# Moving the rounding of the next expert weights from turn steps 4 to 7 to turn steps 8 to 11

### What is the reference?

```python
gate_v = top2_gates(sigmoid(x @ sel_v_w.T)); gate_o = top2_gates(sigmoid(x @ sel_o_w.T))
q = einsum('bsd,hpd->bhsp', x, q_w);  k = einsum('bsd,hpd->bhsp', x, k_w)
xv = einsum('bsd,hedp->bshep', x, v_w)
v = einsum('bshep,bshe->bhsp', xv, gate_v)
att = softmax(einsum('bhqp,bhkp->bhqk', q, k) * SCALE)
ctx = einsum('bhqk,bhkp->bqhp', att, v)
out = einsum('bshep,hepd->bsd', ctx[:, :, :, None, :] * gate_o[..., None], o_w)
```

### What was edited?

Turn steps behind which ScalarE rounds the four pieces of the next weights: 4 to 7 before, 8 to 11 after, in both passes of a head. The rounding of the next query and key weights was behind step 10 and is behind step 13.

```diff
-        ROUND_FROM = 4
+        ROUND_FROM = 8
...
-                            if u == ROUND_FROM + PC + 2 and b == 1 and h < H - 1:
+                            if u == ROUND_FROM + PC + 1 and b == 1 and h < H - 1:
                                 round_qk(h + 1)
```

### What does the profiler show before the change?

How to read it: one execution, slowest core, us unless ns; L and a number is a source line. 1 busy time by engine, 2 the same in 40 slices (tenths; PEclk the granted TensorE clock), 3 DMA queues, 4 the chain that set the end, 5 groups by cost and what they waited for, 6 DMA issues and landing times. The chain is left out here.

```text
span 1408.6 us, 19895 instructions
## 1 busy us (share of the span) xinstructions
PE 1306.7 (93%) x6922; PEld 1086.2 (77%) x6922; DVE 987.0 (70%) x2013; ACT 677.1 (48%) x1353; POOL 752.4 (53%) x631
## 2 busy tenths in 40 slices
PE   8149999999999999999999999999999898968898
PEld 7138888888888888888888888878888786756788
DVE  4867676767677777767676767686768575769852
ACT  4005463636464645454555545454546453435442
POOL 3400414323566667576757685767576888843300
PEclk9669999999999999999999999999999999987899
DMA  6133011322554456354726372637263965020000
GB/s 182 53 95 92 29 40 53 90 83 70 141 135 98 108 132 171 62 134 106 191 42 168 73 195 38 176 64 200 32 174 71 267 99 90 5 71 1 16 16 30
DMA packets 166373, 137.14 MB, mean 97 GB/s; under 512 B 12644, under 2 KB 161412, under 8 KB 166276
## 3 DMA queue, kind: packets, MB, share of 16 engines
q1 hardware_dynamic: 126852, 91.81, 21.3%
q0 software_dynamic: 39424, 44.07, 17.7%
HBM read 74.98 MB, written 60.82 MB: 96 GB/s over the span
## 5 line engine op out<-in xcount | busy, mean ns | idle before, releaser
L908 POOL DMA_INDIRECT acc<-out_sorted,slot x224 | 347.0, 1549 | 66.4 <-issue 64.4
L1354 DVE SCALAR_TENSOR_TENSOR part_v<-pair,gates_v,part_v 128x128 f32<-128x128 f32 x768 | 216.7, 343 | 137.6 <-ACT part_v L1198 137.6
L894 POOL DMA_INDIRECT ctx_sorted<-rows,slot x224 | 218.0, 973 | 151.9 <-DVE rows L1416 86.4
L1380 DVE TENSOR_TENSOR attnT_lo<-turn,attnT_hi 128x512 fp32r<-128x512 f32 x256 | 174.3, 688 | 61.8 <-ACT attnT_hi L1222 61.5
L1198 ACT ACTIVATE part_v<-pair,gates_v 128x128 f32<-128x128 f32 x256 | 81.8, 364 | 275.2 <-PE pair L988 275.2
L1222 ACT ACTIVATE attnT_hi<-turn 128x512 fp32r<-128x512 f32 x256 | 151.6, 599 | 79.3 <-PE turn L1032 76.9
L988 PE MATMUL pair<-wv_lo,yT_hi 128*128 128x512 f32 x512 | 162.3, 398 | 0.0
L988 PE MATMUL pair<-wv_hi,yT_hi 128*128 128x512 f32 x512 | 161.9, 397 | 0.0
L1032 PEld LDWEIGHTS turn<-ident,attn 128*128 128x128 f32 x1024 | 124.4, 140 | 47.7 <-DVE attnT_lo L1380 20.0
L988 PE MATMUL pair<-wv_hi,yT_lo 128*128 128x512 f32 x512 | 161.0, 395 | 0.0
L1032 PE MATMUL turn<-ident,attn 128*128 128x128 f32 x1024 | 152.3, 274 | 7.5 <-DVE attnT_lo L1380 6.6
(11 more groups left out here) (290 smaller groups left out, 2940.5 us busy)
## 6 DMA issues: line engine op xcount, KB each, us to landing
out_sorted<-attn SPq DMA_DIRECT2D x70, 512.0 KB
sorted_ctx<-ctx_sorted SPq DMA_DIRECT2D x70, 256.0 KB
raw<-in_L_ffn_v_w_dram SPq DMA_DIRECT2D x16, 512.0 KB, 5.5
raw<-in_L_ffn_o_w_dram SPq DMA_DIRECT2D x8, 1024.0 KB
ctx_sorted<-zeros SPq DMA_DIRECT2D x2, 2560.0 KB, 13.0
ctx_sorted<-rows,slot POOLq DMA_INDIRECT x224
acc<-out_sorted,slot POOLq DMA_INDIRECT x224, 3.9
acc<-in_x_dram SPq DMA_DIRECT2D x4, 512.0 KB, 5.9
```

What stands on the lines that cost most here:

```text
L894: nc.gpsimd.indirect_dma_start(out=ctx_sorted[h % 2], out_offset=bass.IndirectOffsetOnAxis(ap=slot[:, s, h, b * TB + t:b * TB + t + 1], ax ...
L908: nc.gpsimd.indirect_dma_start(out=acc[:, n, :], out_offset=None, in_=out_sorted[h % 2], in_offset=bass.IndirectOffsetOnAxis(ap=slot[:, s, ...
L1354: ins = nc.vector.scalar_tensor_tensor(out=part_v[:, n % RING, j, :], in0=value_banks(t)[:, e * P:(e + 1) * P], scalar=gates_v[:, n, h, e: ...
L1380: nc.vector.tensor_tensor(attnT_lo[:, u % PT, :], bank_of(turn, n), f32(attnT_hi[:, u % PT, :]), ALU.subtract).then_inc(turn_done, 1)
```

### What were the times without the change?

| | |
|---|---|
| median of 3 runs | 1410.91 us (1409.57 to 1411.92) |
| profiled execution | 1410.4 us, span 1408.6 us, mean granted clock 0.962 |
| TensorE busy | 1306.7 us, 93% |
| VectorE busy | 987.0 us, 70% |
| ScalarE busy | 677.1 us, 48% |
| GpSimd busy | 752.4 us, 53% |
| weight loads of the turn's transposes, waiting for VectorE's attnT_lo | 20.0 us in 29 waits |

### What was expected?

It took TensorE to set the pace: 0.8 us saved per pass against 0.9 to 1.0 paid, plus 1 to 2 us over 13 passes, less 0.8 in the first head, giving 1411.5 us, range 1404 to 1421.

### Did it help?

Run time stayed within half a per cent, up by 0.31%.

The changed kernel takes 1414.63 us (median of 7 runs, 1413.80 to 1415.33) where the kernel before takes 1410.11 us in the same measurement (1408.26 to 1411.92): a ratio of 1.0031, with a 95% interval of 1.0019 to 1.0043. It is 4.5 us slower. The profiled execution has a span of 1412.6 us, against 1408.6 before; TensorE is busy for 1312.1 us, GpSimd for 753.7, and the granted clock is 0.961.

The account below looks back on a forecast made before the run.

Parts of the forecast that it names:

- the cost of one pass: Turn steps of a pass: 0.8 us saved in each of 14 passes, about 0.9 to 1.0 us paid again.
- two stand-stills per pass: Reciprocal and gate_rows each wait for their own GpSimd instruction: another 1.3 us in 13 passes, about 1426 us; slower overall 0.30.
- a late load of sorted tokens: Third sorted load, now behind later weight loads, comes late for the mixes: other way to about 1426 us; slower overall 0.30.
- The saving: Steps 4 to 7: VectorE keeps up once GpSimd's subtract moves away, 0.8 us in each of 14 passes, 11 us in all.
- the second val_lo: Behind step 8's rounding: GpSimd's 5.27 us begin ahead of this small subtract, which grows from 0.28 to about 1.2 us.
- gate_rows would wait: In steps 8 to 12: gate_rows (0.17 us) reads two SBUF tiles and would wait for GpSimd's second instruction.
- step 12 would be 0.9 us late: Turned tile 10, behind the waiting VectorE work, comes back 0.9 us late for step 12.
- The two terms: Per pass, about 0.9 to 1.0 us paid against 0.8 saved: near zero, plus 1 to 2 us over 13 passes.
- the first head: Its pass sorts nothing, so its saving of 0.8 us is taken off the total.
- If gate_rows did not wait: In steps 8 to 12: only 0.4 us per pass is paid and the kernel gains about 5 us.

### Why was the prediction near in its passes and missed the last head?

**The cause of the loss.** The forecast was a change of about zero, 1411.5 us with a range of 1404 to 1421; the kernel took 1414.63 us, 4.5 us or 0.31% more than before. In the 16 turn steps (0 to 15) of a pass, TensorE transposes pieces of attn and VectorE makes the low half of each. In between, VectorE makes val_lo, the low half of a piece of the values, and gate_rows, the gates divided by the softmax sums. ScalarE rounds the next weights behind four of the steps, and GpSimd subtracts them. The cause of the loss is one pass of the 14 in which this rounding moved, the pass of the last head for batch 0. GpSimd's queue has hardly any slack from there to the end of the attention layer (no idle time above 0.38 us in the kernel before and 0.31 after): head 6's low output weights, 40 gathers, the last head's low halves, 16 gathers, the merges of the output tiles. The merges started between 113.1 and 113.6 us behind the first subtract in the kernel before, in the changed one, with that pass put back and with it moved alone. A rounding four steps later starts this chain 3.6 us later and the merges 3.95 us later. With that pass alone put back to steps 4 to 7, the changed kernel took 1409.21 us, ratio 0.9992 to the kernel before (0.9983 to 1.0002). With that pass alone moved in the kernel before, it took 1414.19 us, ratio 1.0028 (1.0018 to 1.0039).

**The step that failed.** The prediction multiplied the cost of one pass by 13 or 14 and took TensorE's steps as the pace everywhere. It treated GpSimd only as the one that holds VectorE up, and never asked which work stood behind the moved subtract in GpSimd's own queue. Neither the sum nor the named ways to a slower time (two stand-stills per pass, or a late load of sorted tokens) held this term, about 4 us. That the time still lay within the range is luck: the range was made from other terms. What was to be read beforehand is ScalarE's wait of 10.47 us for GpSimd's merges in the output phase, and a GpSimd timeline without an idle time above 0.38 us from 1083 to 1196 us. That its busy share over the whole span is only 53% says nothing about that stage.

**What was saved in steps 4 to 7.** The prediction read there that a VectorE subtract of two SBUF tiles stands still for 1.14 us instead of 0.28 while GpSimd subtracts, and that moving GpSimd's work away restores the pace. It does: that val_lo took 0.28 us again and step 7 followed step 6 by 1.12 us, for 1.68 before. The saving was put at 0.8 us per pass. From step 4 to 15 a pass of the kernel before takes 14.62 us. With the changed rounding and both the value split and the gates out of GpSimd's way it takes 13.70 (459.61 to 473.31), so 0.92 was being lost.

**What is paid in steps 8 to 12.** The prediction said that the second val_lo would grow to 1.2 us, that gate_rows would wait, and that step 12 would be 0.9 us late, 0.9 to 1.0 us per pass in all. val_lo took 1.28 us and gate_rows 0.44 for 0.17, but step 12 was only 0.45 late: gate_rows fell near the end of a GpSimd instruction and waited 0.27 us of it. Step 11 was late by 0.31 and step 13 by 0.07, so the pass took 14.55 us against the free 13.70, 0.85 lost. That this total comes near the forecast 0.9 to 1.0 is in part luck, as half of the delay at step 12 didn't come and the rest stood at other steps. The two terms nearly cancel, as forecast. The 13 passes ahead of the last head together took 0.6 us less than before (883.8 us for 884.4). The forecast was 1 to 2 us more, less 0.8 in the first head, whose pass sorts nothing and was to pay nothing. It did pay: its step 11 came 0.7 us late, behind a val_lo of 1.27 us, and the pass took 13.64 us from step 4 to 15 for 13.75, a gain of 0.1. With the last head's pass put back, the kernel's median was 1.3 us below the kernel before, with an interval that includes no change.

**The rivals that were named.** A reciprocal and gate_rows waiting for one GpSimd instruction each did not happen: the reciprocal, which reads one SBUF tile, took 0.19 us in the midst of GpSimd's subtract. (The time given for this case, about 1426 us, should by its own 1.3 us in 13 passes have been 1428.) If gate_rows did not wait, the prediction had a gain of 5 us. It did wait. With the second val_lo alone moved ahead of GpSimd's subtract, and the last head's pass put back, gate_rows waited 1.01 us and the kernel took 1408.45 us. With gate_rows moved behind step 15 as well it took 1399.01 us, ratio 0.9921 (0.9905 to 0.9938), while ScalarE's work in steps 8 to 11 stayed where it was. So the slip of each pass was VectorE standing still, and not ScalarE's load. The late sorted load came, but small: TensorE's waits for sorted groups in the last head went from 4.1 to 5.5 us in all. They end ahead of the wait for GpSimd's merges, and with the pass put back they were still 4.6 us while the loss was gone.

**The tempting wrong cause.** In the changed kernel's last pass TensorE waits 4.47 us for a turned tile where it waited 1.25 before, and 4.5 us was lost. That the two numbers are alike is chance. The last turn step of that pass came 6.7 us later than before, but the next stage began only 3.8 us later, because the output tiles wait for GpSimd's merges anyway, 10.47 us before and 7.73 in the changed kernel. With the last head's low halves computed one batch of gathers earlier the 4.5 us wait vanished, 2.3 us came at the scores, and the kernel still took 1413.85 us, ratio 1.0027 (1.0017 to 1.0037). The 1.8 us that TensorE was earlier came back as 1.7 us of longer waiting in the output phase.

The Trainium skill's page "SBUF — State Buffer", section "Who interferes with whom", says that a VectorE instruction with two SBUF inputs contends with a GpSimd instruction that reads SBUF, and that one with at most one SBUF input, outside the two-port performance modes, does not. The traces agree: while GpSimd subtracted weights in the 14 passes, val_lo took up to 1.30 us for 0.28 and gate_rows up to 1.19 for 0.17, and the reciprocal stayed at 0.19.

### What carries over to other kernels?

When an instruction of an in-order queue is moved later, look at what stands behind it in the queue of each engine that waits for it, stage by stage: one pass whose GpSimd work had no slack behind it outweighed 13 where it had. A short VectorE instruction on two SBUF tiles can wait for the end of a GpSimd subtract that it falls into, up to 1.0 us of the 1.29 here and 5 us where four stood in a row, so place every such instruction outside. Clearing one of two moved the wait (0.8 us less, within the spread of the runs); clearing both gave 10 us. When a wait as long as the loss appears in the trace, check whether another engine sets the end behind it before calling it the cause.

### What was not expected of the hardware?

In the 14 passes with moved rounding, before and after, a small VectorE subtract (0.28 us alone) got through at the end of one of GpSimd's four subtracts, 1.14 to 1.30 us in all. In the last pass of the changed kernel it stood still for all that was left of the four, 5.27 us (1166.32 to 1171.59, where GpSimd's four end at 1171.43), and a larger one (0.7 us alone) for 5.93 us in the run with the low halves moved. In the last pass of four other kernels it ended likewise 0.15 to 0.17 us behind the last of the four: it took 2.04 us in the kernel before, 4.33 with the last head's pass alone moved, 1.20 with it put back and 1.19 with the second val_lo moved as well. The same page of the Trainium skill, in the section "SBUF: two separate sides", has the port pair that VectorE and GpSimd share held "for the whole instruction". The usual passes agree with that; in the last pass VectorE did not get in between the instructions either, and there the measurement decides. What differs is that in the last pass ScalarE had rounded all four pieces long before (the last at 1149.45, the subtracts begin at 1165.92), so that GpSimd had nothing to wait for between them; that this is the reason was not tried.

After the 4.47 us wait the granted clock fell. Over 30 us of the last pass the column PEclk reads 1.00 in the kernel before (the first line) and 0.89 in the changed one (the second):

```profile
1160.00:1190.00 30.00, 28.75 (x154) 23.57 (x153) 22.46 (x44) 15.72 (x32) 25.88 (x19) 1.00 0.56 94
```

```profile
1160.00:1190.00 30.00, 25.52 (x129) 20.92 (x128) 21.42 (x35) 13.90 (x29) 26.00 (x18) 0.89 0.56 96
```

(stretch, its length, busy time of TensorE, its weight loads, VectorE, ScalarE and GpSimd, granted clock, DMA share, GB/s.) From 1172 to 1176 us it read 0.50, the lower level of 1.2 GHz instead of 2.4, and the four transposes of a step took 1.12, 1.06 and 1.05 us for 0.60. This loss too was covered by the wait for GpSimd's merges.
